# A recommendation tower: one looked-up feature moves from one-hot products to gathers in five of eight steps

**Trace summary.** The page is one execution under the profiler, slowest core; times in us unless marked ns, Lnnn a source line. Parts: engine busy times, 40 slices in busy tenths (PEclk is TensorE's granted clock), DMA queues, the critical chain, the costliest instruction groups (busy, mean ns, idle before and its releaser), DMA issues.

```text
span 401.2 us, 8175 instructions
## 1 busy us (share of the span) xinstructions
PE 377.5 (94%) x3104; PEld 363.1 (91%) x3104; DVE 242.2 (60%) x747; ACT 159.8 (40%) x291; POOL 265.7 (66%) x283
## 2 busy tenths in 40 slices
PE   0877989999999999999999999999999999999986
PEld 0866889999999999999999999999999999999975
DVE  3899838980489407990389605992189705992120
ACT  2343254335432444335442354225343354334522
POOL 4777777777777777777777777777776777530020
PEclk9998999999999999999999999999999999999999
DMA  7999375643356442653445442653436533430220
GB/s 188 246 235 211 98 180 141 156 111 103 72 133 129 85 122 65 157 112 91 98 113 134 101 113 62 149 124 79 117 88 146 108 102 72 117 79 0 71 58 0
DMA packets 50331, 45.80 MB, mean 114 GB/s; under 512 B 30443, under 2 KB 42368, under 8 KB 50292
## 3 DMA queue, kind: packets, MB, share of 16 engines
q0 software_dynamic: 8832, 18.09, 19.5%
q1 hardware_dynamic: 28980, 16.17, 16.2%
q10 hardware_dynamic: 12480, 11.02, 12.0%
HBM read 39.27 MB, written 5.98 MB: 113 GB/s over the span
## 4 chain that ended last, share of the span: by engine, by line
PE 89%; POOL 4%; DMA 3%; issue 2%; ACT 1%; DVE 0%
PE shared L605 35%; PE prods L688 24%; PE shared L617 10%; PE shared L639 7%; PE turned L672 7%; POOL rows L298 4%; PE shared L601 3%; DMA rows<-in_tbl,gids 2%; PE prods L617 1%; DMA gids<-in_gather_ids 1%; PE shared L661 1%; ACT products L432 0%; ACT features L420 0%; DVE hid L533 0%; ACT hid L410 0%
## 5 line engine op out<-in xcount | busy, mean ns | idle before, releaser
L298 POOL DMA_INDIRECT rows<-in_tbl,gids x272 | 262.4, 965 | 91.2 <-issue 80.4
L549 DVE TENSOR_SCALAR onehot<-pids,row_id 125x256 fp32r<-125x256 int32 x592 | 183.2, 385 | 16.5 <-PE shared L605 11.9
L605 PE MATMUL shared<-onehot,halves 125*128 125x256 f32 x1232 | 163.8, 291 | 13.8 <-DVE halves L476 10.5
L605 PEld LDWEIGHTS shared<-onehot,halves 125*128 125x128 f32 x1232 | 155.1, 194 | 17.9 <-issue 11.1
L688 PEld LDWEIGHTS prods<-features 128*108 128x108 f32 x1024 | 100.2, 175 | 5.0 <-issue 2.9
L688 PE MATMUL prods<-features 128*108 128x108 f32 x1024 | 101.8, 258 | 2.1 <-ACT features L420 1.1
L399 ACT COPY features<-shared 128x256 f32<-128x256 f32 x80 | 29.8, 373 | 125.4 <-PE shared L605 114.6
L432 ACT COPY products<-prods 108x864 f32<-108x864 f32 x64 | 56.2, 879 | 51.6 <-PE prods L688 51.0
L529 DVE TENSOR_SCALAR hid<-hid,w_sb 128x256 f32<-128x256 f32 x8 | 2.9, 364 | 100.7 <-ACT hid L410 100.7
L617 PE MATMUL shared<-x_half,w_half 128*128 128x256 f32 (+1 forms) x336 | 45.3, 287 | 0.0
L672 PE MATMUL turned<-ident,rows 128*128 128x128 f32 x272 | 39.1, 273 | 2.9 <-DMA rows<-in_tbl,gids 2.6
(11 more groups left out here) (28 smaller groups left out, 83.6 us busy)
## 6 DMA issues: line engine op xcount, KB each, us to landing
pids<-in_pick_ids ACTq DMA_DIRECT2D x74, 128.0 KB, 3.4
scratch<-products SPq DMA_DIRECT2D x62, 91.1 KB
products<-in_tbl SPq DMA_DIRECT2D x10, 448.0 KB
rows<-in_tbl,gids POOLq DMA_INDIRECT x272
x<-scratch SPq DMA_DIRECT2D x47, 52.0 KB
x<-in_bottom_t SPq DMA_DIRECT2D x8, 128.0 KB, 3.1
x<-scratch SPq DMA_DIRECT2D x47, 6.5 KB
hid<-in_w_pairs SPq DMA_DIRECT2D x3, 234.0 KB
```

The lines of the kernel that those rows point to most:

```text
L298: pool.indirect_dma_start(rows[:, q % ROW_SLOTS, j * DIM:(j + 1) * DIM], None, tables[f][:, :], bass.IndirectOffsetOnAxis(ap=gids[:, s, t ...
L549: nc.vector.tensor_scalar(onehot[0:PICK_PART, w % ONEHOT_RING, :], ids[0:PICK_PART, :], row_id[0:PICK_PART, c:c + 1], None, ALU.is_equal). ...
L605: last = nc.tensor.matmul(dst, halves[0:PICK_PART, n, c, half, :], onehot[0:PICK_PART, (g * PICK_CHUNKS + c) % ONEHOT_RING, :], start=(hal ...
```

**Starting point.**

| | before |
|---|---|
| time, median of 3 runs | 403.54 us (403.04 to 404.81) |
| profiled execution, its own time | 403.08 us |
| its span | 401.2 us |
| TensorE matmul busy | 377.5 us, 94% |
| GpSimd busy | 265.7 us, 66% |
| VectorE busy | 242.2 us, 60% |
| ScalarE busy | 159.8 us, 40% |
| mean granted TensorE clock | 0.996 |

**Reference program.**

```python
e = stack([tbl_f[ids[:, f]] for f in range(27)], axis=1)      # 2048 x 27 x 128
z = einsum('bfd,bgd->bfg', e, e).reshape(B, 27 * 27)[:, below_diagonal]
h = concatenate([bottom, z, bottom], axis=1)                  # 128 + 351 + 128
h = maximum(h @ W_top1 + b_top1, 0)                           # 512
h = maximum(h @ W_top2 + b_top2, 0)                           # 256
y = h @ W_top3
```

**Modification.** One of the ten picked features is gathered in steps 1 to 5, for both tiles of a step, and picked in steps 0, 6 and 7. The gathered features of such a tile are 18, which fill the same five turns (4, 4, 4, 4, 2 in place of 4, 4, 4, 4, 1). The ids of the gathers are loaded in two transfers: those of step 0 first, the others after the second table. In step 0, VectorE makes the first 5 of the second table's 8 one-hots ahead of the first split (`low_half(0)`). The diff, cut to its core:

```diff
-GATHERED = [f for f in range(FEATURES) if f not in PICKED]
-SLOTS = GATHERED + PICKED
+GATHERED_TOO = range(1, 6)
+GATHERED = [f for f in range(FEATURES) if f not in PICKED] + PICKED[:1]
+SLOTS = GATHERED + PICKED[1:]
 NG = len(GATHERED)
+def gathers(tile):
+    return NG if tile // TILES in GATHERED_TOO else NG - 1
+def picks_of(s):
+    return range(1 if s in GATHERED_TOO else 0, NP)
...
-def turn_width(i):
-    return min(TURN_WIDTH, NG - TURN_WIDTH * i)
+def turn_width(tile, i):
+    return min(TURN_WIDTH, gathers(tile) - TURN_WIDTH * i)
...
-    p = [("pick", s, n) for n in range(NP)]
+    p = [("pick", s, n) for n in picks_of(s)]
...
             for tile in range(ALL_TILES):
                 s, t = divmod(tile, TILES)
-                for g, f in enumerate(GATHERED):
+                if tile == TILES:
+                    pool.wait_ge(later_gids_loaded, 16)
+                for g, f in enumerate(SLOTS[:gathers(tile)]):
...
-            sp.dma_start(gids[:, :, :], gather_ids[:, :, :]).then_inc(gids_loaded, 16)
+            sp.dma_start(gids[:, 0, :], gather_ids[:, 0, :]).then_inc(gids_loaded, 16)
             for n in range(STAGES):
                 load_table(n)
+                if n == 1:
+                    sp.dma_start(gids[:, 1:, :], gather_ids[:, 1:, :]).then_inc(later_gids_loaded, 16)
...
                 if s == 0:
+                    ahead = ONEHOT_RING - PICK_CHUNKS
                     make_onehots(0, 0)
+                    make_onehots(0, 1, range(ahead))
                     low_half(0)
                     low_half(1)
                     for n in range(1, NP):
-                        make_onehots(0, n)
+                        make_onehots(0, n, range(ahead if n == 1 else 0, PICK_CHUNKS))
...
-                for n in range(NP):
+                for n in picks_of(s):
                     make_onehots(s, n)
```

More of the change, by code:

```diff
@@ L133 @@
 LAST_UNIT = UNITS - 1
+PICKS = [(s, n) for s in range(STEPS) for n in picks_of(s)]
+PICK_PLACE = {pick: g for g, pick in enumerate(PICKS)}
 def pair_rows():
@@ L205, in build @@
         gids_loaded = sem("gids_loaded")
+        later_gids_loaded = sem("later_gids_loaded")
         pids_loaded = [sem(f"pids_loaded{n}") for n in range(PIDS_RING)]
@@ L374, in load_pids @@
             def load_pids(g):
-                s, n = divmod(g, NP)
+                s, n = PICKS[g]
                 place, loaded, _ = pids_of(g)
@@ L397, in copy_shared @@
                 if what == "pick":
-                    dst = features[:, :, :, NG + n, :].rearrange("d t m g -> d (t m) g")
+                    dst = features[:, :, :, NG - 1 + n, :].rearrange("d t m g -> d (t m) g")
                     nc.scalar.copy(dst, bank[:, 0:STEP].rearrange("d (g x) -> d x g", g=QUADS)).then_inc(shared_free, 1)
-                    if NP <= s * NP + n + PIDS_RING < STEPS * NP:
-                        load_pids(s * NP + n + PIDS_RING)
+                    if NP <= PICK_PLACE[s, n] + PIDS_RING < len(PICKS):
+                        load_pids(PICK_PLACE[s, n] + PIDS_RING)
                 elif what == "h1":
@@ L417, in copy_turned @@
                 act.wait_ge(turned_full, q + 1)
-                width = turn_width(i)
+                width = turn_width(tile, i)
                 dst = features[:, tile % TILES, :, TURN_WIDTH * i:TURN_WIDTH * i + width, :]
@@ L534, in weigh, with make_onehots @@
                                                        ALU.mult, ALU.add).then_inc(weighted_ready, 1)
-            def make_onehots(s, n):
-                g = s * NP + n
+            def make_onehots(s, n, chunks=range(PICK_CHUNKS)):
+                g = PICK_PLACE[s, n]
                 ids, loaded, value = pids_of(g)
                 dve.wait_ge(loaded, value)
-                for c in range(PICK_CHUNKS):
+                for c in chunks:
                     w = g * PICK_CHUNKS + c
@@ L547, in make_onehots @@
                         else:
-                            dve.wait_ge(shared_full, PLACE[("pick",) + divmod(before, NP)] + 1)
+                            dve.wait_ge(shared_full, PLACE[("pick",) + PICKS[before]] + 1)
                     nc.vector.tensor_scalar(onehot[0:PICK_PART, w % ONEHOT_RING, :],
@@ L595, in pick @@
                     pe.wait_ge(low_ready, n + 1)
-                elif s == 1 and n == 0:
+                elif g == NP:
                     pe.wait_ge(low_ready, NP)
@@ L665, in transpose_rows @@
                 q = tile * TURNS + i
-                pe.wait_ge(gathered[q % ROW_SLOTS], 16 * sum(turn_width(p % TURNS) for p in range(q % ROW_SLOTS, q + 1, ROW_SLOTS)))
+                pe.wait_ge(gathered[q % ROW_SLOTS], 16 * sum(turn_width(*divmod(p, TURNS)) for p in range(q % ROW_SLOTS, q + 1, ROW_SLOTS)))
                 if q >= 2:
                     pe.wait_ge(turned_free, q - 1)
-                for j in range(turn_width(i)):
+                for j in range(turn_width(tile, i)):
                     last = nc.tensor.transpose(turned[q % 2][:, j, :], rows[:, q % ROW_SLOTS, j * DIM:(j + 1) * DIM],
```

**Outcome.** Run time went down by 1.6%.

| | before | after |
|---|---|---|
| time, median of 6 runs each | 402.47 us (401.8 to 404.81) | 396.20 us (395.56 to 397.75) |
| ratio to before, 95% interval | | 0.9842 (0.9807 to 0.9877) |
| profiled execution, its own time | 403.08 us | 397.47 us |
| its span | 401.2 us | 395.6 us |
| TensorE matmul busy | 377.5 us, 94% | 366.3 us, 93% |

The kernel became faster by 1.6%, about 6.3 us. Ratios leave out a run that is over 1.5% slower than the fastest of its kernel; there was one, of 407.69 us in the last experiment.

A forecast was written before the change was run, and what follows sets the result against it. The prediction took TensorE, 94% busy, to bound the kernel. It summed 8.75 + 1 - 0.5, about 9.2 us off 403.5, to a forecast of 394.3 us, between 392.8 and 397.8.

The forecast's parts named there:

- a dropped pick: Steps 1 to 5 on TensorE: one pick less, two transposes more, 1.75 us a step, 8.75 us in five.
- less work on VectorE: VectorE loses work along with the pick in steps 1 to 5; claimed to be worth nothing.
- a loss of 0.7 a step: Steps 1 to 5: 36 gathers need 45.0 us against 44.3 left to TensorE; 3.5 us in five steps.
- 3 us of lead: Gathers still some 3 us in hand at step 1's last turn; wait at most about 1 us near steps 4 and 5.
- The start's microsecond: Start: smaller id transfer lands 1 to 2 us sooner, which takes about 1 us off TensorE's wait for gathered rows.
- a wait of 2.58 us in step 0: TensorE's wait for gathered rows at 34.48 us, expected to shrink by about 1 us.
- The early one-hots: Step 0: five one-hots fill VectorE's idle 1.00 us before the first split, delay it about 0.4; counted as nothing.
- The rival: Gathers stretch past 1.28 us; at 1.32 a step lasts 47.5 us, end near 410 us; slower by over 0.5%: 0.02.

The follow-up runs named there:

- the last experiment: Kernel before, with the sixth pick's eight one-hots in steps 1 to 5 made over 128 of 256 columns, TensorE's work kept; ratio 0.9887 (0.9822 to 0.9952).

**Why the prediction was right in direction and some 3 us too large in gain.**

**The main cause.** A step went from TensorE's pace to GpSimd's. With the 18th gather of a tile left out and all else kept, a step lasted 43.6 us and the kernel took 0.9694 of the time before, against 0.9842 with the gathers in. The full change ran its steps 2 to 5 in 45.04 to 45.29 us, close to 36 gathers at 1.25 us, 45.0. So the change took 46.1 - 43.6 = 2.5 us a step off TensorE's path, 12.5 in five steps, and the gathers took 7.5 of it back: the five steps gained 4.98 us. Gathering the feature in three of the five steps instead gave the same time (ratio 0.9835), since the steps between let GpSimd regain its lead: the second of the three lasted 43.57 us, without a wait.

**TensorE's share of the gain was sized too small.** The prediction took a dropped pick at its matmuls, 1.95 us, and 1.75 after two added transposes; it said that less work on VectorE is worth nothing. That failed. VectorE needs 20.9 us for 67 one-hots, 2.5 us for a pick's eight, and so is slower than the matmuls; it starts a step 13 one-hots ahead and by the last two picks has used them up. These took 4.62 us where they can take 3.91. With the one-hots of one middle pick shortened and TensorE's work untouched they took 3.91 us in three of five steps. The 1.75 us counted and these 0.71 make 2.46, which is the 2.5 us a step that was measured. The time of that kernel, 0.9887 (0.9822 to 0.9952) of the time before, points the same way, but from three runs that lie 4.3 us apart. VectorE was called 60% busy, but the end of the picks in each step was its own.

**GpSimd's rate was read rightly and its price wrongly.** The prediction counted 1.25 us a gather, 45.0 us a step, and set it against 44.3 us of TensorE, a loss of 0.7 a step that 3 us of lead would mostly cover: 0.5 us in the sum. With the true 43.6 the gap is 1.4 us a step, and the lead was gone in step 1, where TensorE already waited 0.69 us. GpSimd itself had lost 1.5 us of it: some gathers between 43 and 58 us lasted 1.06 to 1.96 us in place of 0.94, and the last one of step 1 began at 94.88 us where the count gives 93.3. TensorE took the rest by coming to step 1 1.76 us sooner and being some 0.7 us faster in it. The two errors, 12.5 us where 8.75 was counted and 7.5 taken back where 0.5 was, partly cancel, and that the time still fell inside the stated range is in part luck. Once GpSimd sets the pace, a larger saving on TensorE only makes its wait longer. Five steps at 45.0 us against 46.1 are 5.5 us, and that, near the 4.98 measured, is what the count of gathers alone would have said. On such a count the Trainium skill, Perfetto Trace Analysis, section "GPSIMD Engine Instruction", says to time GpSimd's instructions by the spacing of their starts and not by their reported duration; the trace agrees: the gathers are reported with 0.94 us, and the steps run at the spacing of 1.25.

**The start's microsecond did not show beside the gathers.** The prediction held that a smaller id transfer lands 1 to 2 us sooner and shortens a wait of 2.58 us in step 0. In four kernels with the smaller transfer the first gather began at 5.34 to 6.27 us, in four with the large one at 5.78 to 6.19: in none was it 1 us sooner. The wait shrank to 0.41 in the full change, but with the old start and the gathers alone it did not occur at all, and that kernel took the same ratio (0.9838) as the full change. The changed start alone did gain, 0.9939 (0.9899 to 0.9979) of the time before, and its profile has that gain in step 0; which part of the start did it stays open. In the full change the 1.76 us by which TensorE reached step 1 sooner in the profile could not last: GpSimd was only 0.27 us ahead of its old time, so what TensorE won there it waited out in the steps behind. The early one-hots were rightly counted as nothing: the fourth pick of step 0 began at 21.04 us with them, and at 20.95 with the gathers alone, without them.

**A loss in untouched steps was not foreseen.** Steps 6 and 7 became longer by 0.45 and 0.69 us. In both, the last two picks took 4.60 us, against 4.16 and 3.91 before, and VectorE needed 20.9 us for 67 one-hots where it had needed 20.4 and 19.3 (349.37 + 11.52 - 341.58). Before, GpSimd's last gather ended at 355.0 us, and it had paused ahead of it; after, it issues gathers until 362. Three other kernels agree: with the start alone, gathers ended at 351.3 us and the 67 one-hots of step 7, which ended at 358.5, took 19.3; with the gathers alone, or in three steps, gathers ran on past their end and they took 20.9. That the gathers slow the one-hots is still an inference from such spacings, not tested by a run of its own.

**The rival.** The way to end slower, gathers stretched past 1.28 us, did not come: steps of 45.04 to 45.29 us are 1.25 to 1.26 us a gather.

**What to carry to other kernels.**

Before work is moved from a busy engine to a less busy one, divide the step by the work of each: at 36 gathers of 1.25 us the step cannot be shorter than 45.0 us, however much the first engine is relieved, and a busy share of 66% over the span does not show it. When an engine feeds another through a ring, look at the end of the step rather than its start: the ring hides the slower feeder until it is used up. Where two engines come out this close, moving the work in every other step gave the same time (ratios 0.9835 and 0.9842) with fewer gathers.

**What the runs showed of the hardware that was not expected.**

One-hots of one shape came at different spacings. VectorE's rows for three stretches of the kernel before (columns: count, duration min/median/max in ns, first and last start in us):

```profile
L549 DVE TENSOR_SCALAR onehot<-pids,row_id x12: 334/342/546, 344.4 to 347.5; 125x256 fp32r<-125x256 int32 x12
...
L549 DVE TENSOR_SCALAR onehot<-pids,row_id x24: 334/342/551, 347.5 to 354.6; 125x256 fp32r<-125x256 int32 x24
...
L549 DVE TENSOR_SCALAR onehot<-pids,row_id x22: 334/343/548, 354.6 to 360.3; 125x256 fp32r<-125x256 int32 x22
```

While GpSimd issued nothing (the first and the third row), starts were 3.1 / 11 = 0.28 and 5.7 / 21 = 0.27 us apart; beside gathers (the second), without a wait of 0.18 us in it, 6.9 / 23 = 0.30. The DMA engines' share in the three was 0.70, 0.58 and 0.14, so the spacing follows the gathers rather than the traffic. Two stretches do not fit: the first 8 one-hots of the kernel before and the first 13 of the full change, most of them beside the first gathers, took 2.27 / 8 = 0.28 and 3.60 / 13 = 0.28 us each. The Trainium skill, "SBUF — State Buffer", section "Who interferes with whom", describes a port pair that VectorE and GpSimd share and that one of them holds exclusively; whether that is the cause here, no run shows.

After a short wait of TensorE the clock fell in some executions. With the gathers alone it waited 1.55 us at 55.11 us; between 58 and 66 us the granted clock was 0.82 on average (0.50 from 58 to 60 us), so a part of that stretch ran at 1.2 GHz and the rest at 2.4, and the 64 products there took 7.94 us. In the full change the same turn waited 1.96 us, the clock stayed at 1.00, which is 2.4 GHz, and they took 6.33. With the extra gathers left out it waited 2.86 us there, and the clock of the same stretch was 0.72. TensorE was idle for a little in all three, and what decides is not seen in these runs.
